# A mixture-of-experts kernel: first expert's rows picked by matrix products, routing and experts in one block, last expert combined by slot

## The edit

Routing and experts become one block without a barrier between them. The first expert's activations are no longer read back from DRAM: VectorE builds, for each of the eight token tiles, a 128 x 321 matrix of zeros and ones (`pick`) that says which token stands in which slot of expert 0, and TensorE multiplies the two f16 halves of the normalised tokens by it, 64 matmuls of 321 columns in all. The indirect writes to `xbuf` then run beside the first expert. The order of ScalarE's and VectorE's work during the first expert is written out anew. At the end, the rows of experts 0 to 6 are fetched and added while the last expert is computed, `out` is stored, and the last expert's rows are added by slot: a small table (`last_rows`) gives each slot's token and gate, the stored rows of `out` are fetched by slot, added to, and scattered back by three indirect DMAs. The last expert's final products go by output column, with the transposes between the columns.

```diff
+def route_and_experts(nc, rwT, w1, w2, stage, w_hi, w_lo, stage_in, stage_hi, stage_lo, x1, slot_i, gates, last_i, last_row, last_rows, xbuf,
+                      obuf, out, ident):
...
+        place = sb("place", [P, CAP], f16)
+        first_rank = sb("first_rank", [P, B], f32)
...
+        turned = [pt[0], pt[1], ph[0]]
+        pick = h_lo
+        place_i = hf[:, 0, :].bitcast(i32)
+        zeros = final[:, 0, :]
+        xt = xg[:, 0:2, :].rearrange("p a (c t) -> p a c t", c=EC)
+        shares = o_sb[:, 0:2, :].rearrange("p a (b t) -> p (a b) t", b=TH)
+        halves = pair[:, :, 1, :].bitcast(f16)
+        xn_hi, xn_lo = halves[:, :, 0:D], halves[:, :, D:2 * D]
+        ps, pl, pr = po[2:4], ph[0], ph[1]
+        low = [pt[0], pt[1], ph[0], ph[1]]
+
...
+                sp.wait_ge(zeroed, 4)
+                for i in range(CT):
+                    sp.dma_start(last_rows[P * i:P * i + ROWS[i], :], blank[0:ROWS[i], :]).then_inc(filled, 16)
+                for s in range(NST, 8):
+                    load(0, s)
+                with nc.Fori(1, E_, engines=(mybir.EngineType.SP,), hint_back_edge=True) as e:
+                    for s in range(8):
+                        load(e, s)
+                for t in range(B):
+                    sp.wait_ge(summed, t + 1)
+                    sp.dma_start(out[t], x1[:, t, :]).then_inc(stored, 16)
...
+                gp.wait_ge(made, 5)
+                gp.tensor_copy(place[:, :], place_i[:, :]).then_inc(made, 1)
+                for t in range(B):
+                    gp.wait_ge(xn_ready, t + 1)
+                    gp.tensor_copy(xn_hi[:, t, :], xn3[:, t, :]).then_inc(xn_hi_ready, 1)
+                gp.wait_ge(filled, 16 * (-(-(E_ - 1) * CAP // P) + CT))
...
+                body(0)
+                gp.wait_ge(send_ready, 3)
+                gp.memset(final[:, :, :], 0.0).then_inc(whose_set, 1)
+                gp.memset(whose[:, :, :], DROPPED).then_inc(whose_set, 1)
+                for t in range(B):
+                    gp.indirect_dma_start(last_rows, bass.IndirectOffsetOnAxis(ap=last_i[:, t:t + 1], axis=0),
+                                          last_row[:, t, :], None, bounds_check=CAP - 1, oob_is_err=False).then_inc(sent, 16)
+                gp.wait_ge(sent, 16 * B * (TOPK + 1))
+                gp.wait_ge(whose_set, 2)
+                for i in range(CT):
+                    gp.dma_start(whose[0:ROWS[i], i, :], last_rows[P * i:P * i + ROWS[i], :]).then_inc(whose_in, 16)
+                with nc.Fori(1, E_ - 1, engines=(mybir.EngineType.Pool,), hint_back_edge=True) as e:
+                    body(e)
+                gp.wait_ge(o_stored, 16 * CT * (E_ - 1))
+                for t in range(B):
+                    for k in range(TOPK):
+                        gp.indirect_dma_start(pair[:, t, k, :], None, obuf,
+                                              bass.IndirectOffsetOnAxis(ap=slot_i[:, k, t:t + 1], axis=0)).then_inc(got[t // 4], 16)
+                gp.wait_ge(whose_ready, 3)
+                gp.wait_ge(stored, 16 * B)
+                for i in range(CT):
+                    gp.indirect_dma_start(final[:, i, :], None, rows_out,
+                                          bass.IndirectOffsetOnAxis(ap=whose_i[:, i:i + 1], axis=0),
+                                          bounds_check=B * T - 1, oob_is_err=False).then_inc(final_in, 16)
+                for i in range(CT):
+                    gp.wait_ge(final_ready, i + 1)
+                    gp.indirect_dma_start(rows_out, bass.IndirectOffsetOnAxis(ap=whose_i[:, i:i + 1], axis=0),
+                                          final[:, i, :], None, bounds_check=B * T - 1, oob_is_err=False).then_inc(final_out, 16)
+                gp.wait_ge(final_out, 16 * CT)
...
+                split_x(0, range(EC))
+                silu(0, 0)
+                split(0, 4)
+                silu(0, 1)
+                split(0, 5)
+                split(0, 6)
+                silu(0, 2)
+                split(0, 7)
+                split(1, 0)
+                split(1, 1)
+                silu(0, 3)
+                for s in (2, 3, 4, 5):
+                    split(1, s)
+                split_x(1, range(EC))
+                split(1, 6)
+                with nc.Fori(1, E_ - 1, engines=(mybir.EngineType.Activation,), hint_back_edge=True) as e:
...
+                def add_pairs(t):
+                    dve.wait_ge(got[t // 4], 64 * TOPK)
+                    dve.scalar_tensor_tensor(x1[:, t, :], pair[:, t, 0, :], gates[:, 0, t:t + 1], x1[:, t, :],
+                                             ALU.mult, ALU.add).then_inc(step, 1)
+                    dve.wait_ge(step, t + 2)
+                    dve.scalar_tensor_tensor(x1[:, t, :], pair[:, t, 1, :], gates[:, 1, t:t + 1], x1[:, t, :],
+                                             ALU.mult, ALU.add).then_inc(summed, 1)
+
...
+                def body(e, last):
+                    split_h(e, 0)
+                    split(e, 7)
+                    split_h(e, 1)
+                    if last:
+                        dve.wait_ge(whose_in, 16 * CT)
+                        dve.tensor_copy(whose_i[:, :], whose[:, :, 0]).then_inc(whose_ready, 1)
+                        dve.tensor_tensor(x1[:, :, :], x1[:, :, :], xn3[:, :, :], ALU.add).then_inc(step, 1)
+                        dve.wait_ge(step, 1)
+                    if not last:
+                        split(e + 1, 0)
+                        split(e + 1, 1)
+                    split_h(e, 2)
+                    if last:
+                        for t in range(5):
+                            add_pairs(t)
+                        for f in range(4):
+                            split_h(e, 3, range(f, f + 1))
+                            if f < 3:
+                                add_pairs(5 + f)
+                    else:
+                        split(e + 1, 2)
+                        split_h(e, 3)
+                        for s in (3, 4, 5):
+                            split(e + 1, s)
+                        split_x(e + 1, range(EC))
+                        split(e + 1, 6)
+                    read_out(e, last)
+
                 steps = Steps(dve, v_step)
 
                 def do(instruction):
...
+                for t in range(B):
+                    dve.wait_ge(xn_hi_ready, t + 1)
+                    dve.tensor_tensor(xn_lo[:, t, :], xn3[:, t, :], xn_hi[:, t, :], ALU.subtract).then_inc(picked, 1)
...
+                do(dve.scalar_tensor_tensor(first_rank[:, :], rank_e[:, :, 0], 1.0, both[:, :, 0], ALU.add, ALU.mult))
+                for t in range(B):
+                    dve.tensor_scalar(pick[:, t, :], place[:, :], first_rank[:, t:t + 1], None, ALU.is_equal).then_inc(picked, 1)
+                split(0, 0)
+                send_rows(0)
+                split_x(0, range(2))
+                send_rows(1)
+                split_x(0, range(2, EC))
+                split(0, 1)
+                split_h(0, 0)
+                split(0, 2)
+                split_h(0, 1)
+                split(0, 3)
+                split(0, 4)
+                split_h(0, 2)
+                split(0, 5)
+                split(0, 6)
+                split_h(0, 3)
+                split(0, 7)
+                weigh_rows()
+                for s in (0, 1, 2, 3):
+                    split(1, s)
+                split_x(1, range(EC))
+                for s in (4, 5, 6):
+                    split(1, s)
+                read_out(0, False)
+                with nc.Fori(1, E_ - 1, engines=(mybir.EngineType.DVE,), hint_back_edge=True) as e:
+                    body(e, False)
+                body(E_ - 1, True)
+                for i in range(CT):
+                    dve.wait_ge(o_turned, CT * (E_ - 1) + i + 1)
+                    dve.wait_ge(final_in, 16 * CT)
+                    dve.scalar_tensor_tensor(final[0:ROWS[i], i, :], turned[i][0:ROWS[i], :], whose[0:ROWS[i], i, 1:2],
+                                             final[0:ROWS[i], i, :], ALU.mult, ALU.add).then_inc(final_ready, 1)
 
...
+                def last_output(e):
+                    s = SLOT["b", FQ - 1]
+                    wait_split(e, s)
+                    pe.wait_ge(h_ready, 16 * e + 16)
+                    for i in range(EC):
+                        for f in range(4):
+                            at = 4 * ((FQ - 1) % 2) + f
+                            for n, (w_part, h_part) in enumerate(mm_terms(w_hi, w_lo, h_hi, h_lo)):
+                                last = pe.matmul(po[i][:, 0:CAP], w_part[:, s, f, P * i:P * i + P], h_part[:, at, :],
+                                                 start=False, stop=f == 3 and n == 2)
+                        last.then_inc(b_done, 1)
+                        if i:
+                            turn_column(e, i - 1)
+                    turn_column(e, EC - 1)
+
+                def turn_column(e, j):
+                    if j == 0:
+                        pe.wait_ge(o_ready, CT * e)
```

(135 more changed lines are left out.)

329 lines of the change are left out of this document (103 added, 226 removed).

## The program it belongs to

```python
def _L0_ffn_ref(x, router_w, w1, w2):          # x: 8 x 128 tokens of 512, already layer-normed
    ...                                        # 8 experts, top 2, capacity = 1.25 * N * K / E + 1 = 321
    probs = jax.nn.softmax(xf @ router_w.T, axis=-1)
    k_probs, k_idx = jax.lax.top_k(probs, K)
    k_probs = k_probs / jnp.sum(k_probs, axis=-1, keepdims=True)
    onehot = jax.nn.one_hot(flat_e, E, dtype=jnp.int32)
    rank = jnp.take_along_axis(jnp.cumsum(onehot, axis=0) - 1, flat_e[:, None], axis=1)[:, 0]
    keep = rank < capacity
    buf = jnp.zeros((E, capacity, H), x.dtype).at[flat_e, slot].add(dispatched)
    h = jax.nn.silu(jnp.einsum('ech,ehf->ecf', buf, w1))          # w1: 8 x 512 x 2048
    out_buf = jnp.einsum('ecf,efh->ech', h, w2)                   # w2: 8 x 2048 x 512
    pair_out = out_buf[flat_e, slot] * keep[:, None].astype(x.dtype)
    combined = jnp.sum(pair_out.reshape(N, K, H) * k_probs[..., None], axis=1)
    return combined.reshape(B, T, H) + x
```

## The kernel as it stood

| | us |
|---|---|
| time, median of three (range) | 1901.54 (1897.61 to 1905.48) |
| the profiled execution | 1901.13 |
| its span | 1899.6 |
| PE (TensorE) busy in the span | 1658.3 |
| landing of a 1 MB weight quarter after its issue, whole kernel, median | 6.0 |
| the same in the stretch from 1347 to 1440 us | 7.4 |

### One profiled run, no edit

How to read it: one execution, slowest core, us unless ns; L and a number is a source line. 1 busy time by engine, 2 the same in 40 slices (tenths; PEclk the granted TensorE clock), 3 DMA queues, 4 the chain that set the end, 5 groups by cost and what they waited for, 6 DMA issues and landing times. The chain is left out here.

```text
span 1899.6 us, 42285 instructions
## 1 busy us (share of the span) xinstructions
PE 1658.3 (87%) x17402; PEld 1141.5 (60%) x17402; DVE 1175.3 (62%) x1333; ACT 773.6 (41%) x970; POOL 432.3 (23%) x364
## 2 busy tenths in 40 slices
PE   5899799999999998998998996848339999999991
PEld 3556566666666666666665663726217777777771
DVE  4667457567567567567657664686756656666632
ACT  4335244435336335345354342156524434443420
POOL 1322131232222212312222365330140000000003
PEclk9999899999999999999999996868659999999996
DMA  6434233142142242232322342400364455545404
GB/s 221 119 85 107 68 96 95 43 112 79 43 112 79 50 106 79 64 91 80 82 83 72 77 121 65 146 1 3 132 234 171 146 198 182 191 147 182 138 15 147
DMA packets 101311, 202.21 MB, mean 106 GB/s; under 512 B 24892, under 2 KB 24892, under 8 KB 101038
## 3 DMA queue, kind: packets, MB, share of 16 engines
q1 hardware_dynamic: 91454, 170.74, 30.4%
q0 software_dynamic: 9712, 29.23, 4.9%
HBM read 127.57 MB, written 18.91 MB: 77 GB/s over the span
## 5 line engine op out<-in xcount | busy, mean ns | idle before, releaser
L566 DVE TENSOR_REDUCE mx<-sc 128x4 f32<-128x2048 f32 x128 | 293.2, 2291 | 77.6 <-PE sc L775 77.0
L428 ACT ACTIVATE probs<-sc 128x1024 f32<-128x1024 f32 x256 | 248.3, 1025 | 68.9 <-PE sc L808 68.9
L392 ACT ACTIVATE v_sb<-proj 128x512 f32<-128x512 f32 x128 | 76.4, 597 | 381.0 <-PE proj L736 381.0
L588 DVE TENSOR_TENSOR acc_v<-acc_v,probs 128x1024 f32<-128x1024 f32 x96 | 137.5, 1432 | 108.8 <-ACT probs L428 107.3
L331 POOL TENSOR_TENSOR acc_g<-probs 128x1024 f32<-128x1024 f32 x32 | 75.5, 2359 | 518.1 <-ACT probs L428 518.0
L736 PE MATMUL proj<-w_hi,ctx_hi 128*128 128x256 f16 x1024 | 159.8, 280 | 22.1 <-DVE ctx_lo L528 19.3
L1002 DVE SCALAR_TENSOR_TENSOR w_lo<-stage_w,w_hi 128x2048 f16<-128x2048 f32 x64 | 144.4, 2289 | 43.5 <-ACT w_hi L996 43.4
L736 PE MATMUL proj<-w_hi,ctx_lo 128*128 128x256 f16 x1024 | 158.8, 279 | 0.0
L736 PE MATMUL proj<-w_lo,ctx_hi 128*128 128x256 f16 x1024 | 158.1, 278 | 0.0
L2012 PE MATMUL po<-h_lo,w_hi 128*128 128x321 f16 x512 | 154.1, 301 | 0.0
L2012 PE MATMUL po<-h_hi,w_lo 128*128 128x321 f16 x512 | 154.0, 301 | 0.0
(11 more groups left out here) (273 smaller groups left out, 2802.0 us busy)
## 6 DMA issues: line engine op xcount, KB each, us to landing
stage_w<-in_w SPq DMA_DIRECT2D x64, 1024.0 KB, 6.0
stage<-in_ctxT SPq DMA_DIRECT2D x64, 512.0 KB, 5.5
ks<-k_hi SPq DMA_DIRECT2D x256, 128.0 KB, 2.3
ks<-k_lo SPq DMA_DIRECT2D x128, 128.0 KB, 2.4
wq_f<-in_wiT POOLq DMA_DIRECT2D x24, 256.0 KB, 4.1
xbuf<-zeros SPq DMA_DIRECT2D x20, 256.0 KB
obuf<-o_sb POOLq DMA_DIRECT2D x16, 256.0 KB, 2.5
xg<-xbuf POOLq DMA_DIRECT2D x14, 256.0 KB, 5.5
```

The source lines that it names most:

```text
L392: act.activation(v_sb[:, half, 2 * n:2 * n + 2, :], proj[where % 2][:, :].rearrange("p (c d) -> p c d", c=2), ACT.Copy, scale=1.0 / WSCALE ...
L428: act.activation(probs[:, u % 4, :], unit_scores(u), ACT.Exp, scale=1.0 / sqrt(HD)).then_inc(e_ready, 1)
L566: dve.tensor_reduce(mx[:, :, kb], sc[:, :, :], AX.X, ALU.max).then_inc(m_read, 1)
L588: dve.tensor_tensor(acc_v[:, :], acc_v[:, :], probs[:, (0, 0, 1, 2)[part], :], ALU.add).then_inc(sum_v, 1)
```

## A guess before measuring

The prediction kept TensorE busy without a gap at full clock between the two ends of the expert stage, and put the change at those ends: 1901.5 - 16 - 28 = 1857.5 us, range 1841 to 1875.

## On the chip

Run time went down by 1.7%.

The changed kernel took 1870.1 us (median of four, 1865.6 to 1871.9) against 1900.9 us (1897.6 to 1905.5) before: ratio 0.9833, 95% interval 0.9804 to 0.9861, so 31 us faster. The profiled execution has a span of 1866.9 us.

A forecast was written before the change was run, and what follows sets the result against it.

The forecast's parts named there:

- 16 at the front: Routing to expert 1: product starts 25 us earlier, 10 us charged, late read-out and lower clock behind it; net gain 16 us.
- the end's term: Last expert and tail: fetches run inside the last expert, about 10 us left after the products; gain 28 us.
- 25 us for this step: Front: 0/1 matrices and 64 matmuls take some 12 us, so expert 0's first product starts near 1386, 25 us earlier.
- the chain that was forecast: Experts 0 to 1: loads wait for VectorE's splits, expert 1's rows are split late, TensorE waits from 1436; 10 us charged.
- the forecast's first step: Inside expert 0: VectorE has three more weight splits, 2.2 us each, to do there.
- The last products start about 4 us late: Last expert: VectorE's last splits stand behind four of the sums, so the last products start about 4 us late.
- About 10 us after the products: Tail: fetching out by slot and three scatters leave about 10 us after the products.
- The rival: GpSimd's 16 indirect DMAs take 69 us; expert 1 and last products wait; about 1908 us; chance of slower 0.02.

## Looking back

### Why the prediction was right, and where it missed

The forecast was 1857.5 us, 44 us faster (16 at the front, 28 at the end); the kernel took 1870.1, 31 faster. The direction was right and the time inside the range, but the end's term was nearly twice too large: it was off by 12.2 us, and the time by 12.6.

**The main cause of the gain is the picking.** Expert 0's first product no longer waits for 16 indirect writes and the read-back. It starts 38.9 us after the start of routing (ScalarE's first weight split there) instead of 63.2, where TensorE had waited 33.3 us for the read-back, and with the picking alone undone it started at 64.0 again and the kernel took 1895.6 us, 25.5 more. That run kept the single block, so the barrier between routing and experts was worth nothing there. The forecast had 25 us for this step and was right; the 0/1 matrices cost 1.8 us for all eight, a little less than the 0.3 us each that it had.

**Between experts 0 and 1 the kernel gave back 10.3 us, as much as forecast, and by the chain that was forecast; how that chain starts is only in part known.** (The stretch from expert 0's first product to the first transpose of expert 6's output took 406.0 us after and 395.7 before.) The forecast charged 10 us because three more weight quarters and the gate arithmetic fall inside expert 0, so that expert 1's loads and the split of its rows come late. TensorE did wait there, 11.1 us, from 1435.6 on. ScalarE's timeline of the kernel after shows what it waited for:

```profile
1434.14 1.91 ACT L996 ACTIVATE w_hi<-stage_w 128x2048 f16<-128x2048 f32 x1 [6.74 <-DMA stage_w<-in_w]
1439.17 1.91 ACT L996 ACTIVATE w_hi<-stage_w 128x2048 f16<-128x2048 f32 x1 [3.12 <-DMA stage_w<-in_w]
1443.85 1.91 ACT L996 ACTIVATE w_hi<-stage_w 128x2048 f16<-128x2048 f32 x1 [2.77 <-DMA stage_w<-in_w]
1445.67 0.75 ACT L1741 ACTIVATE xt_hi<-ptx 128x321 f16<-128x321 f32 x2
```

The rows of expert 1 (last line) stand behind quarters 3, 4 and 5 of its weights, each of which waits for a load, and a load waits for a VectorE split. That chain was forecast, and its size was right (10 us charged, 10.3 measured). But in the kernel with the picking undone, where quarters 0 to 3 are split ahead of expert 0, the wait was still 10.0 us. So the three extra splits, the forecast's first step, are not needed for it, and that the size came out right is in part luck. Quarters 4 to 6 stayed late in that kernel (ScalarE split them 9 to 18 us behind the first product, in the kernel before from 1 us ahead of it to 4 us behind it), and no run put them back. What the runs do show is that the written order of the work makes TensorE wait there: with the rows split ahead of quarters 2 to 5 the wait only moved to the read-out of expert 0 (10.9 us), and with the read-out moved up too both waits went, one of 4.9 us was left, and the stretch took 398.0 us, 8.0 less. That is read from the traces; the times are too close to show it.

**The end's gain was forecast as 28 us and is 15.8 in the two traces (the tail after the last product fell by 26.5, from 41.9 to 15.4, and the last expert's time up to its last product rose by 10.7, from 51.1 to 61.8).** Of these, 3.4 us are the barrier that stood there; beside a kernel that has the new front and one block but the old end, the new end saves 12.4 us in the traces and 9.6 in the times. The last products end later and the tail is longer than the sum had it:
- "The last products start about 4 us late": the last expert took 10.7 us more than before. TensorE waited 7.4 us; behind the hole the first 24 products took 5.7 us, where 12 took 1.65 at full clock, so 2.4 us more; and three groups of transposes between the output columns took 0.3 us each. The forecast had the fetches start 15 us into expert 7 (which began at 1786.4) and end near 41. They started after 16.8, the last one's row ended after 41.8, but its rows were there only after 46.2. The first of the 16 fetches took 4.80 us, while VectorE ran its sum of `x1` and the normalised tokens from 1802.7 to 1807.1. With VectorE's sums put behind its splits the last products ended 4.6 us sooner.
- "About 10 us after the products": 15.4. The three indirect writes were issued in 3.6 us and landed at most 3.2 us after their issue, and some 7 us more passed to the end of the span, for which the forecast had nothing. With plain stores by SyncE in their place (to the wrong rows) the tail is 7.0 us and the kernel takes 9.0 us less.

The fetch that took 4.80 us began 0.5 us after VectorE's sum and ended 0.9 us after it. By the Trainium skill ("SBUF — State Buffer", section "SBUF: two separate sides") VectorE and GpSimd share a pair of SBUF ports, and a VectorE instruction with two inputs in SBUF, once it has started, blocks a GpSimd instruction that reads SBUF until it ends. The trace agrees if the fetch, whose slot numbers lie in SBUF, is such a reader, which no run tested: 4.80 us with the sum beside it, 0.94 to 0.98 us for ten of the other 15 fetches.

**The rival**, in which GpSimd's indirect DMAs slow down to 4 us each and the kernel ends at 1908, did not come: the 16 writes beside expert 0 took 0.97 to 2.81 us each and were done at 1405.2, and expert 1's rows were asked for at 1411.5, long before their use. The 4.03 us that it took its pace from is one write of the kernel before, at 1386.2, beside the same sum of 4096 columns (1385.0 to 1389.4). In the changed kernel that sum stands in the last expert, and one fetch there took 4.80 us.

### What to carry to other kernels

Where a whole stage waits for a scatter and a read-back and the next stage needs only a part of it, get that part by a product with a 0/1 matrix and let the scatter run beside it: 64 matmuls replaced a wait of 33.3 us, and the kernel is 25.5 us faster than with that step alone undone. When two stages are joined, write the engines' lists so that what the matmul engine needs first (the next rows, the read-out of a bank) stands ahead of whatever still waits for a load. And when a tail is hidden under the last stage, count what its new waits do to that stage's last products, and let no indirect write be the last thing in the program if a plain one can be.

### What the runs showed of the hardware that I had not expected

- After three indirect writes by GpSimd the span went on for 9.2 us past the last one's row, with no instruction in it; with three plain stores by SyncE only 4.0 us passed from the last sum to the end, stores included. By the Trainium skill ("DMA: Bandwidth & Descriptors", section "Anatomy of one DMA — SWDGE (gpsimd) path") most of the fixed cost of a DMA that GpSimd issues is completion latency, which can be long when it writes to HBM. In this trace the three writes landed at most 3.2 us after their issue, so that latency does not explain the 9.2 us: some 7 us come behind the last landing.
- A barrier between two blocks cost nothing where a read-back waited anyway (63.2 us to the first product with it, 64.0 without) and 3.4 us where GpSimd had to go on at once (from the last product to the end of the span 41.9 us with it, 38.5 without).
- Where the trace shows TensorE idle for 11.1 and 7.4 us, the granted clock of those stretches is 0.69 and 0.61, and the products behind them run partly at the lower level of 1.2 GHz (PEclk 0.88 from 1448 to 1460 and 0.79 from 1842 to 1853).
- The slowest indirect DMA of GpSimd stood beside one VectorE sum of two f32 operands of 4096 columns: 4.03 us for a write in the kernel before, 4.80 us for a fetch in the changed kernel, against 0.94 to 0.98 us for most others. In the kernel with the new front and the old end the sum was over before the fetches began, and the slowest of the 16 took 1.46 us.
